# One expert's low gate and up weights: from VectorE to GpSimd, inside the gather loop

**Trace summary.** The page is one execution under the profiler, slowest core; times in us unless marked ns, Lnnn a source line. Parts: engine busy times, 40 slices in busy tenths (PEclk is TensorE's granted clock), DMA queues, the critical chain, the costliest instruction groups (busy, mean ns, idle before and its releaser), DMA issues.

```text
span 1079.3 us, 18285 instructions
## 1 busy us (share of the span) xinstructions
PE 998.3 (92%) x4720; PEld 769.8 (71%) x4721; DVE 615.3 (57%) x1001; ACT 311.4 (29%) x588; POOL 337.3 (31%) x458
## 2 busy tenths in 40 slices
PE   7999999799999999999999999998999999999900
PEld 6788888566666666666678888887778887888700
DVE  5767644655555555555455546766466544666535
ACT  4412224333333333333422223334211111111100
POOL 0000023232333332000065421113333336677175
PEclk9999999899999999999999999999899999999955
DMA  8711256989877878433478854346554458899797
GB/s 318 256 51 39 79 194 217 283 258 275 247 249 236 256 233 253 159 110 108 158 242 277 277 184 137 127 122 200 176 156 142 160 166 259 297 319 318 266 292 245
DMA packets 144968, 225.11 MB, mean 209 GB/s; under 512 B 15368, under 2 KB 76296, under 8 KB 144792
## 3 DMA queue, kind: packets, MB, share of 16 engines
q1 hardware_dynamic: 115024, 127.44, 35.1%
q0 software_dynamic: 27824, 93.34, 28.5%
q10 hardware_dynamic: 2072, 3.71, 1.0%
HBM read 145.79 MB, written 78.64 MB: 208 GB/s over the span
## 4 chain that ended last, share of the span: by engine, by line
PE 87%; POOL 4%; DMA 3%; DVE 3%; issue 2%; ACT 1%; ACTq 0%; POOLq 0%; DVEq 0%
PE ps_gu L1076 33%; PE ps_o L1076 22%; PE ps_o L1173 11%; POOL last_z L835 3%; PE ps_gu L991 2%; PE ps_hT L991 2%; PE ps_o L1124 2%; PE ps_xT L991 2%; PE ps_yT L991 2%; PE ps_o L1023 1%; PE ps_r L1213 1%; PE ps_r L1051 1%; PE ps_yT L1124 1%; PE ps_hT L1124 1%; PE ps_yT L1213 1%
## 5 line engine op out<-in xcount | busy, mean ns | idle before, releaser
L1076 PE MATMUL ps_o<-ffn_w,rows_T 128*128 x936 | 240.6, 406 | 2.5 <-DVE rows_T L1852 1.7
L1076 PE MATMUL ps_gu<-gu_w,rows_T 128*128 x852 | 239.4, 430 | 1.8 <-DVE rows_T L1852 1.3
L1076 PEld LDWEIGHTS ps_gu<-gu_w,rows_T 128*128 128x128 f32 x852 | 161.8, 190 | 68.0 <-issue 35.1
L1076 PEld LDWEIGHTS ps_o<-ffn_w,rows_T 128*128 128x128 f32 x936 | 173.0, 191 | 40.3 <-issue 4.0
L835 POOL DMA_INDIRECT gather_ring<-in_x,idx x71 | 71.7, 1010 | 289.2 <-DMA x_slots<-gather_ring 175.9
L1173 PE MATMUL ps_o<-down_w,hid_T 128*128 x284 | 133.9, 594 | 1.1 <-ACT hid_T L1388 0.6
L1852 DVE TENSOR_TENSOR rows_T<-ps_xT,rows_T 128x512 fp32r<-128x512 f32 x126 | 86.8, 689 | 73.2 <-ACT rows_T L1388 72.8
L1388 ACT ACTIVATE rows_T<-ps_xT 128x512 fp32r<-128x512 f32 x126 | 76.0, 603 | 114.5 <-PE ps_xT L991 107.3
L2037 DVE TENSOR_TENSOR res<-ps_o,bias 128x512 f32<-128x512 f32 x78 | 53.9, 691 | 94.0 <-PE ps_o L1076 81.0
L1076 PE MATMUL ps_gu<-sh_w,rows_T 128*128 128x512 f32 x384 | 99.2, 405 | 0.5 <-DVE s_hid L1868 0.5
L1076 PE MATMUL ps_gu<-x_T,sh_w 128*128 128x512 f32 x384 | 91.1, 391 | 0.0
(11 more groups left out here) (189 smaller groups left out, 1295.4 us busy)
## 6 DMA issues: line engine op xcount, KB each, us to landing
ffn_slots<-res SPq DMA_DIRECT2D x78, 256.0 KB, 2.8
rows<-x_slots SPq DMA_DIRECT2D x284, 64.0 KB
cond_slots<-res SPq DMA_DIRECT2D x71, 256.0 KB
x_slots<-gather_ring POOLq DMA_DIRECT2D x35, 512.0 KB, 5.5
we_raw<-in_L_ffn_We SPq DMA_DIRECT2D x32, 256.0 KB, 4.1
x_in<-in_x SPq DMA_DIRECT2D x7, 1024.0 KB, 7.2
gu_raw<-in_L_cond_w_gate SPq DMA_DIRECT2D x8, 512.0 KB, 3.9
gu_raw<-in_L_cond_w_up SPq DMA_DIRECT2D x8, 512.0 KB, 6.6
```

The source lines that it names most:

```text
L1076: ins = pe.matmul(dst, lhs(l, c), rhs(r, c), start=n == 0, stop=n == len(steps) - 1)
```

**Old kernel.**

| | before |
|---|---|
| median of 3 runs | 1081.72 us (1076.68 to 1084.37) |
| profiled execution's own time | 1081.06 us |
| its span | 1079.3 us |
| granted TensorE clock, mean | 0.964 |
| PE busy | 998.3 us (92%) |
| DVE busy | 615.3 us (57%) |
| ACT busy | 311.4 us (29%) |
| POOL busy | 337.3 us (31%) |
| chain that ended last | PE 87%, POOL 4%, DMA 3%, DVE 3% |
| DVE L1876 gu_w<-gu_raw,gu_w x8, median of one | 2282 ns, from 133.3 to 196.4 us |

**Reference program.**

```python
# first layer (B, S, H = 4, 1024, 512; E = 8; M = 256; K = 2; SM = 512)
scores = softmax((x @ wt.T + repeat(g @ wg.T, s)) / 2)
topk_w, topk_idx = top_k(scores, 2); topk_w /= topk_w.sum(-1) + 1e-20
gp = leaky(einsum('th,ehm->etm', x, w_gate))      # leaky slope 0.01
up = einsum('th,ehm->etm', x, w_up)
y_all = einsum('etm,emh->eth', gp * up, w_down)
y = (y_all[topk_idx, t] * topk_w).sum(1) + leaky(x @ sw_gate) * (x @ sw_up) @ sw_down
# second layer (one matrix of 512 x 512 and one bias for each of 8 experts)
topw, sel = top_k(y @ Wg.T, 2); topw = softmax(topw)
out = x + sum over the two of topw * (y @ We[sel].T + be[sel])
```

**Patch.** The subtraction for expert 6, the last of the eight, is taken out of VectorE's program, where it stood between the transpose of slot 2 and the first `hidden`. GpSimd does it instead, after its gather of slot 5 and the store of slots 2 and 3. It waits there until ScalarE has written all eight high halves, then subtracts, then waits for seven counts of `gu_lo`, and raises the semaphore by three with a copy of one column.

```diff
@@ GpSimd, the gather loop @@
                 gather_by(idx[0][:, s:s + 1], gather_ring[:, group % 2, s % GROUP, :], xf, gathered[0][group % 2])
                 if s % GROUP == GROUP - 1 and group:
                     store_ring(group - 1)
+                if s == 2 * GROUP + 1:
+                    last = SPLIT_ORDER[-1]
+                    pool.wait_ge(gu_hi, E)
+                    after(nc.gpsimd.tensor_tensor(gu_w[:, last, 1, :, :], gu_raw[last][:, :, :],
+                                                  gu_w[:, last, 0, :, :].bitcast(F32), ALU.subtract))
+                    pool.wait_ge(gu_lo, E - 1)
+                    nc.gpsimd.tensor_copy(cols[:, 0:1], idx[0][:, 0:1]).then_inc(gu_lo, GU_AHEAD)
             for group in range((NS - 1) // GROUP - 1 + (NS % GROUP == 0), (NS - 1) // GROUP + 1):
                 store_ring(group)
@@ VectorE @@
             gu_low(3)
             gu_low(5)
             turn_rows(2, 0)
-            gu_low(6, counts=GU_AHEAD)
             hidden(0, 0, first=True)
             rows_lo(0, 2, 0)
             hidden(1, 1)
```

**Outcome.** The kernel needs nearly the same time, 0.40% more.

| | before | changed |
|---|---|---|
| median, 22 runs each | 1077.68 us (1073.86 to 1084.37) | 1082.13 us (1078.58 to 1086.41) |
| ratio to before, 95% interval | | 1.0040 (1.0028 to 1.0052) |
| profiled execution's own time | 1081.06 us | 1081.86 us |
| its span | 1079.3 us | 1080.1 us |
| busy PE, DVE, POOL | 998.3, 615.3, 337.3 us | 997.4, 618.1, 339.4 us |

The change makes the kernel 0.4% slower, 4.45 us by the medians; the interval of the ratio (1.0028 to 1.0052) leaves out 1. The two profiled spans lie only 0.8 us apart, since the profiled execution of before took 3.4 us more than the median: among other things TensorE waited 1.34 us at 912.13 us for a gather of the second layer, and its next twelve products took 4.61 us instead of 3.05.

The account below looks back on a forecast made before the run. TensorE was taken to bound the kernel, except at the passage to the slots. Of some 2.1 us gained, about 0.7 stays; later slow stores cost a little more: +0.5 us expected, 1082 us predicted, range 1077.5 to 1088.

Parts of the forecast that it names:

- +0.5 us: Whole kernel: net change expected, nearly nothing, after the gain that stays, gathers only just ahead of TensorE and slow stores.
- The removed piece, 2.17 us: Passage to the slots: VectorE's subtraction for expert 6, 2.17 us, stands on the chain directly ahead of slot 0's hidden work.
- slots 0 to 3 run 2.1 us earlier: First slots: with VectorE's subtraction for expert 6 taken out, slots 0 to 3 should run about 2.1 us earlier.
- GpSimd's subtraction takes twice VectorE's, 4.3 us: GpSimd after the last high half at 192.2: estimated at twice VectorE's 2.17, 4.3 us, ending near 196.6.
- If the neighbouring subtractions slow each other by 2 us: VectorE's neighbouring subtractions and GpSimd's: if they slow each other by 2 us, it ends 1 us behind; no chance given.
- Slots 4 and 5 are in memory near 204.8: After GpSimd's subtraction: gathers 2.2 us, store within 5.7; then load 2.8, transpose 1.1, parts 2; slot 4 near 210.7.
- the lost lead costs about 1 us in a dozen pairs: Later slots: lost 25 us gather lead exposes store, load and transpose, about 1 us per pair: 1094 us; over 1% slower, 0.06.

**Why the prediction held in its number and missed in its sum.**

The prediction named 1082 us with 1077.5 to 1088, and most weight on a change within 1%. The kernel measured 1082.13. But it expected +0.5 us, and the change cost 4.45 us (1082.13 against 1077.68, ratio 1.0040, 1.0028 to 1.0052; in a repeat 1.0048, 1.0023 to 1.0074). The number was met by luck: the +0.5 us was added to the median of the three first runs of the kernel before, 1081.72 us, which lay 4 us above its later 1077.68.

**The main cause.** Two delays lie one behind the other. GpSimd's subtraction and VectorE's own did not run at once: VectorE's last subtraction grew from 2.28 to 6.61 us, and slot 2 started 15.80 us after slot 0 instead of 13.64. And GpSimd, stopped ahead of the gathers of slots 6 and later until VectorE's stretched subtraction was done (from 164 to 200 us), delivered slot 4's rows late: slot 4 began 27.77 us after slot 0 instead of 24.37, and 30.00 in the repeat. Neither alone gave the loss in time: with the subtraction behind slot 11's gather, so that the collision stays and the stop of the gathers goes, the ratio was 1.0000 (0.9982 to 1.0017); with the stop alone, without a subtraction, 1.0004 (0.9983 to 1.0025). Neither reaches the 1.0028 at which the changed kernel's interval begins. These two ran on another chip than the repeat and were never run beside the changed kernel, and the one without a subtraction also keeps the gain of VectorE's removed piece and has a stop 4.3 us shorter. How many of the 4.45 us belong to each delay is not settled: in single profiled executions the stop moved slot 9 by 1.0 us or 6.0 (51.17 and 56.19, against 50.16 without it), with a load of slot 4's rows of 3.54 and 5.18 us; and how the delay at the slots becomes time at the end is not settled either, for with the collision alone slot 9 came 2.1 us late and the time was level.

Point by point:

- *The removed piece, 2.17 us, stands directly ahead of slot 0's hidden work.* Right. With the collision out of the way, slot 2 began 11.48 us after slot 0 instead of 13.64.
- *So slots 0 to 3 run 2.1 us earlier.* Wrong twice. In the changed kernel slot 2 was 2.16 us late. And with neither stop nor subtraction TensorE, 2.2 us early, stood 4.65 us for the last load of down weights, which landed 14.15 us after issue: 1080.77 us, no gain (1.0007, 0.9985 to 1.0029). The step looked at the wait that ended last and not at the one under it: in the profile of before the product that needs this load began at 205.28 us, and the load had landed at 204.2 (issued at 194.07, 10.1 us), so that only 1.1 of the 2.2 us were free of it. With TensorE's wait for it two slots later, slot 4 was 1.55 us ahead of before and the median 1.7 us below (0.9981, 0.9955 to 1.0007). That this load swallows the gain in the common execution is likely, not shown: the intervals with and without the moved wait overlap.
- *GpSimd's subtraction takes twice VectorE's, 4.3 us, and ends near 196.6.* The size was right, 4.53 us when it ran clear of VectorE's subtractions; its end was 197.44, since it first waited 0.94 us for VectorE.
- *If the neighbouring subtractions slow each other by 2 us, the gain turns to a loss of 1 us.* This is the step that failed. It was kept as a side case and mis-sized: VectorE stood for the whole of GpSimd's work, 4.33 us longer, and GpSimd's gathers in turn waited for VectorE, resuming at 200.44 instead of 196.6. The Trainium skill states the rule, in SBUF — State Buffer, "SBUF: two separate sides": the ports that VectorE and GpSimd share are an exclusive lock, held for a whole instruction, and a VectorE instruction with two SBUF inputs takes part in it. The traces agree: GpSimd's subtraction stood 0.94 us behind VectorE's, then VectorE's next 4.47 us behind GpSimd's. Where GpSimd's was held back until VectorE's seven were done, it took 4.53 us, and beside it VectorE's transpose and its operations with one PSUM input ran on at their usual 1.10 and 0.40 us.
- *Slots 4 and 5 are in memory near 204.8, and slot 4 can start near 210.7.* The mechanism was right: rows, store, load, transpose, in that order, did set slot 4. (Its own terms, 196.6 + 2.2 + 5.7, give 204.5 and not 204.8.) The rows were in memory at 206.6 and slot 4 started at 214.56. GpSimd came free 3.8 us later than forecast (200.4 against 196.6), the gathers and the store took 6.2 us instead of 7.9, and the load took 5.1 us from issue to transpose (206.66 to 211.75) instead of 2.8.
- *The strongest way to the other side: the lost lead costs about 1 us in a dozen pairs.* It did not come. From slot 5 on the slots followed each other by 4.74 us as before; VectorE waited for rows 8 times, 7.2 us in all (twice and 2.1 us before), and TensorE did not stand for them again.

The prediction left the clock out. The table of windows of the changed kernel (stretch; busy us of each engine; PEclk is the granted clock as a share of full speed, then DMA share and GB/s), then the kernel before:

```profile
195.00:200.00 5.00, 0.00 (x0) 0.00 (x0) 5.00 (x2) 0.00 (x0) 2.62 (x2) 0.65 0.77 291
200.00:205.00 5.00, 3.07 (x8) 2.24 (x9) 4.22 (x8) 1.96 (x4) 2.72 (x3) 0.50 0.47 140
205.00:210.00 5.00, 5.00 (x17) 3.36 (x16) 1.03 (x3) 0.82 (x3) 2.69 (x3) 0.83 0.52 165
```
```profile
200.00:205.00 5.00, 4.58 (x15) 3.40 (x14) 2.59 (x5) 0.98 (x2) 2.22 (x3) 0.63 1.10 306
205.00:210.00 5.00, 5.00 (x20) 3.29 (x19) 2.55 (x4) 1.75 (x4) 1.44 (x2) 1.00 0.68 241
```

After 7.3 us of idling (5.2 before) the clock stood at 0.50, the 1.2 GHz level, through the whole stretch from 200 to 205 us; slot 2's products took 4.93 us against 4.41 before. That the longer idling is the reason is not shown: in the repeat, after the same 7.3 us, they took 4.52 us; in the kernel before with only TensorE's wait for the down weights moved, after 5.2 us, 5.12; and in the four kernels in which TensorE idled 3.0 us, 4.61 to 5.38.

**What to carry to other kernels.**

Before moving an elementwise instruction from VectorE to GpSimd, look at what VectorE does in the same microseconds: here two subtractions that each read two SBUF tensors ran one after the other, and the wait hid as busy time of one long instance (6.61 us in a group with a median of 2.28; compare the maximum with the median). An instruction put into the program of an engine that feeds a pipeline should not wait there for something that comes 28 us later; put it where what it waits for is already done. And before counting a removed piece as gain, list the second wait under it: here a load had landed 1.1 us before its use, under a piece of 2.2 us. Last, do not take the time from marks in one trace: over nine traced executions the part of the program behind the first layer's slots differed by up to 5.2 us, whatever happened before it.

**What the runs showed of the hardware.**

- A subtraction of two SBUF tensors of 128x2048 fp32 takes 4.53 us on GpSimd and 2.28 us on VectorE, a ratio of 1.99. The Trainium skill gives 4497 and 2293 ns for an addition of that size (GPSIMD Engine Reference, "Elementwise — side-by-side cycle accounting"); the trace agrees.
- GpSimd's gather instructions seem to be held by VectorE's subtractions in the same way. In the timeline of the kernel before, one that usually takes 0.95 to 0.98 us took 2.51 us and ended 0.85 us after VectorE's subtraction. The five other traces in which gathers ran at that point show the same: 1.87, 1.90, 2.38, 2.82 and 3.02 us, each ending 0.81 to 0.86 us after that subtraction. Kernel before:

```profile
186.39 2.28 DVE L1876 TENSOR_TENSOR gu_w<-gu_raw,gu_w 128x2048 fp32r<-128x2048 f32 x1
...
187.01 2.51 POOL L835 DMA_INDIRECT gather_ring<-in_x,idx  x1 [3.85 <-DMA x_slots<-gather_ring]
```

No run isolated this. Gathers that started before such a subtraction, or 0.02 us after its start, took their usual 0.97 or 0.98 us, and one that started 0.11 us after it took 3.02 us, so the order of the starts seems to matter.
- The last load of down weights, 1 MB, landed 9.7 to 14.2 us after its issue in the six traces in which the gathers and stores went on up to it, and 6.3 to 7.1 us after it in the three in which they had stood still since 163 or 164 us (6.4 in the repeat of the changed kernel). The stop of GpSimd thus seems to have a side that helps. That the missing gathers and stores are the reason was not isolated.
